# A gated recurrent block: W_i rounded in two parts, the gate projected right behind u, the convolution read from PSUM, and a small early read by ScalarE

**Profiler page.** How to read it: one execution, slowest core, us unless ns; L and a number is a source line. 1 busy time by engine, 2 the same in 40 slices (tenths; PEclk the granted TensorE clock), 3 DMA queues, 4 the chain that set the end, 5 groups by cost and what they waited for, 6 DMA issues and landing times.

```text
span 82.3 us, 996 instructions; the slowest of 8 cores (82.0 to 82.3 us)
## 1 busy us (share of the span) xinstructions
PE 76.2 (93%) x334; PEld 58.7 (71%) x334; DVE 71.8 (87%) x114; ACT 61.3 (74%) x85; POOL 15.1 (18%) x38
## 2 busy tenths in 40 slices
PE   2977899999999999999999999999999999999940
PEld 2976897444788888888864788888888874688810
DVE  0177899899999995999999999999999999999830
ACT  6015996979799649997999998999999999144000
POOL 4004007889896600000000000000000000000000
PEclk9999999999999999999999999999999999999999
DMA  0950800476672108960000000000000000000273
GB/s 8 275 163 7 304 14 3 124 215 158 266 201 57 71 0 222 216 244 22 0 0 0 0 8 0 0 0 0 0 0 0 0 0 0 0 0 0 113 269 127
DMA packets 3140, 6.36 MB, mean 77 GB/s; under 512 B 448, under 2 KB 704, under 8 KB 3136
## 3 DMA queue, kind: packets, MB, share of 16 engines
q1 hardware_dynamic: 3136, 6.31, 26.0%
HBM read 5.26 MB, written 1.05 MB: 77 GB/s over the span
## 4 chain that ended last, share of the span: by engine, by line
PE 79%; DVE 9%; DMA 4%; ACT 2%; issue 1%; DVEq 0%
PE psB L314 31%; PE psA L314 28%; PE psC L314 9%; PE psB L508 5%; PE psC L508 5%; DMA x_in<-x 4%; DVE stats L717 2%; DVE xk L767 2%; DVE xt_lo L750 2%; DVE xr L759 1%; PE psC L355 1%; ACT w_hi L557 1%; DVE xn L733 1%; ACT std L562 1%; ACT xt_hi L570 1%
## 5 line engine op out<-in xcount | busy, mean ns | idle before, releaser
L787 DVE SCALAR_TENSOR_TENSOR y<-u,par,y 128x512 f32<-128x512 f32 x18 | 12.6, 745 | 0.3 <-ACT y L590 0.3
L645 ACT ACT_TABLE_LOAD x9 | 11.5, 1283 | 0.9 <-PEq L1017 0.7
L314 PE MATMUL psA<-xt_hi,w_hi 128*128 128x256 f32 (+1 forms) x24 | 7.3, 373 | 0.0
L314 PE MATMUL psA<-y_hi,w_hi 128*128 128x512 f32 x18 | 7.1, 394 | 0.0
L314 PE MATMUL psA<-xt_lo,w_hi 128*128 128x512 f32 (+1 forms) x28 | 7.0, 343 | 0.0
L314 PE MATMUL psA<-y_hi,w_lo 128*128 128x512 f32 x18 | 7.0, 389 | 0.0
L314 PE MATMUL psB<-ident 128*128 128x128 f32 x28 | 5.3, 366 | 1.5 <-POOL minus_half L968 1.5
L314 PE MATMUL psA<-xt_hi,w_lo 128*128 128x256 f32 (+1 forms) x24 | 6.5, 340 | 0.0
L314 PEld LDWEIGHTS psB<-ident 128*128 128x128 f32 x28 | 5.0, 278 | 1.5 <-POOL minus_half L968 1.5
L717 DVE BATCH_NORM_STATS2 stats<-x_in 128x6 f32<-128x256 f32 x8 | 2.9, 414 | 3.0 <-DMA x_in<-x 3.0
L956 POOL TENSOR_SCALAR sp<-sp 128x3 f32<-128x3 f32 x6 | 5.3, 877 | 0.5
(11 more groups left out here) (134 smaller groups left out, 197.6 us busy)
## 6 DMA issues: line engine op xcount, KB each, us to landing
x_in<-x SPq DMA_DIRECT2D x4, 256.0 KB, 3.2
x_in<-x_t SPq DMA_DIRECT2D x2, 512.0 KB, 6.6
z<-weights SPq DMA_DIRECT2D x2, 384.0 KB, 4.3
w_full<-weights SPq DMA_DIRECT2D x3, 256.0 KB, 2.7
out_t<-acc SPq DMA_DIRECT2D x3, 256.0 KB, 2.4
a<-weights SPq DMA_DIRECT2D x1, 576.0 KB, 4.6
hb<-weights SPq DMA_DIRECT2D x1, 576.0 KB, 4.8
w_full<-weights SPq DMA_DIRECT2D x1, 384.0 KB, 4.1
```

The source lines that it names most:

```text
L314: return nc.tensor.matmul(dst, lhs, rhs, start=start, stop=stop)
L645: nc.scalar.activation(table_probe[:, 1 + n:2 + n], table_probe[:, 0:1], function)
L787: V.scalar_tensor_tensor(out=y[:, c, :], in0=u[:, c, at:at + T], scalar=pcol("conv_w", c * TAPS + n), in1=y[:, c, :], op0=ALU.mult, op1=AL ...
```

**Timings so far.**

| what | value |
|---|---|
| device time, median of 3 | 84.91 us (84.71 to 85.23) |
| span of the profiled execution, slowest core | 82.3 us (all cores 82.0 to 82.3) |
| TensorE busy | 76.2 us, 93% of the span |
| VectorE busy | 71.8 us, 87% |
| ScalarE busy | 61.3 us, 74% |
| GpSimd busy | 15.1 us, 18% |
| mean granted TensorE clock | 0.992 to 1.000 of full speed |

**Computes.**

```python
xn = layernorm(x)
# Hawk
gate, u = xn @ Wg.T, xn @ Wi.T                      # 256 -> 384
y  = causal_depthwise_conv(u, taps=4) + conv_b
ig, rg = sigmoid(y @ lru_Wi.T + bi), sigmoid(y @ lru_Wg.T + bg)
alpha = exp(-8 * softplus(lam) * rg)
h  = scan(h = alpha * h + sqrt(1 - alpha**2 + 1e-6) * ig * y)
a  = (gelu(gate) * h) @ Wo.T
# RWKV channel mix
xr, xk = mix(xn, shifted xn, mu_r), mix(xn, shifted xn, mu_k)
f  = sigmoid(xr @ W_r.T) * (relu(xk @ W_k.T)**2 @ W_v.T)
out = x + a + f
```

**Modification.**

- W_i is rounded and split in two parts, one for each 128 rows. TensorE makes the first pass of u between the two groups of transposes, where four dummy products stood.
- The gate of group A comes right behind u, ahead of k and r; u and gate have other PSUM tensors.
- u isn't copied to SBUF: the taps read it from PSUM, and GpSimd adds the three tokens that cross from A to B.
- For B the normalising moves from VectorE to ScalarE. So does the rounding of y, W_k and W_r. The rounding of xk and xr and the squares of alpha move the other way.
- The gelu of B comes after the last tanh. Two table loads go. GpSimd takes over one exponential.
- The last product finishes its first 128 channels earlier. ScalarE issues the last store, and at its start a read of 16 columns of W_i.

```diff
+                        if k == 0:
+                            pe.wait_ge(xn_ready[n], j - n * HALF + 1)
...
+                if n == 0:
+                    pe.wait_ge(w_hi_ready["Wi"], k + 1)
+                pe.wait_ge(xt_hi_ready, XT_STEP[n] + k + 1)
+                half_passes(n, w_hi, xt_hi, k, start=(k == 0))
...
@@ project_r(A)
+                    pe.wait_ge(gate_taken, 1)
...
@@ gate_product_as_y_comes
+                for c in range(LATE):
+                    pe.wait_ge(conv_tap[0][c], g + 1)
...
             transpose_half(0)
-            keep_warm(KEEP_WARM)
+            project_u_high(0, 0)
             transpose_half(1)
-            project_u_half(0)
-            project_u_half(1)
+            project_u_high(0, 1)
+            project_u_weight_low(0)
+            project_u_low(0)
+            project_u_high(1, 0)
+            project_u_high(1, 1)
+            project_u_weight_low(1)
+            project_u_low(1)
+            project_gate(A)
             project_k(A)
             project_r(A)
-            project_gate(A)
...
@@ ScalarE
+            nc.scalar.dma_start(wi_edge[:, :], stored("Wi")[:, 0:EDGE]).then_inc(edge_loaded, 16)
...
-            take_xt_high(0)
-            round_weight("Wi")
-            take_xt(0)
-            take_xt_high(1)
-            take_xt(1)
+            for k in range(KD):
+                take_xt_high(0, k)
+                round_weight_part("Wi", k)
+            for k in range(KD):
+                take_xt_high(1, k)
             round_weight("Wg")
-            preload_table(ACT.Exp, 1)
...
+            take_xt(0, half_tokens[0])
+            take_xt(1, half_tokens[1])
+            preload_table(ACT.Gelu, 1)
...
+                begin_y(A, c)
+            round_weight("lru_Wi")
+            gelu_gate_A()
+            high(A, 0)
+            high(A, 1)
             square_k(A)
...
+            act.wait_ge(outB_ready, len(end_parts))
+            nc.scalar.dma_start(out_groups[B][:, c, t], acc[B][:, c, t]).then_inc(out_stored, 16)
...
@@ VectorE
             variance(0, first)
+            tile_statistics(A, HALF)
+            reciprocal_deviation(0, half_tiles[0])
             normalise(0, A, first)
-            statistics(1, A, second)
+            statistics(1, A, second[1:])
...
-            split_weight("Wi")
+            for k in range(KD):
+                split_weight_part("Wi", k)
             split_xt(0, half_tokens[0])
...
             split_xt(1, half_tokens[1])
+            split_weight("Wg")
...
             mix_k(A)
-            mix_r(A)
...
+            take_u_tail(slice(0, KH - 1))
+            mix_r(A)
...
-            normalise(2, B, every)
...
+            V.tensor_copy(xk_hi[:, :, :], xk[:, :, :]).then_inc(xk_hi_ready, 1)
+            V.tensor_copy(xr_hi[:, :, :], xr[:, :, :]).then_inc(xr_hi_ready, 1)
...
+                V.scalar_tensor_tensor(out=y[:, c, late:T], in0=u_psum[:, c, 0:T - late],
...
+            for c in range(KH):
+                square_alpha_B(c)
```

More of the change, by code:

```diff
@@ L1 @@
+import math
 from contextlib import ExitStack
@@ L24 @@
 WARM_UP = 10
-KEEP_WARM = 4
+EDGE = 16
 LOG1P_TERMS = 7
@@ L96, in hawk_rwkv_block @@
         xt_psum = [psC, psB, psC]
[L97 to L103, removed]
+        u_psum = psA
+        gate_psum = psB
+        k_psum = [psC, psA]
+        r_psum = psB
+        ig_psum = [psA, psB]
+        rg_psum = [psB, psA]
+        v_psum = [psC[:, :, :], psA[:, 0:KD, :]]
         sb("to_the_next_512_bytes", [P, 96])
@@ L143, in hawk_rwkv_block @@
         rstd = sb("rstd", [P, TT])
+        minus_rstd = sb("minus_rstd", [P, TT])
+        shift = sb("shift", [P, TT])
+        u_tail = sb("u_tail", [P, KH, HALO])
+        carry = sb("carry", [P, HALO, KH, HALO])
         half_bi = sb("half_bi", [P, KH])
@@ L294, in _ @@
             sp_eng.wait_ge(gate_ready, 1)
+            load_weight("lru_Wg")
+            load_weight("Wo")
+            sp_eng.wait_ge(ig_ready[0], 1)
             load_weight("W_v")
[L296 to L301, removed]
+            sp_eng.wait_ge(xn_ready[0], HALF)
+            sp_eng.wait_ge(xn_ready[1], HALF)
+            sp_eng.dma_start(x_res[A], xt_groups[A]).then_inc(xres_loaded[A], 16)
+            sp_eng.wait_ge(xn_ready[2], TT)
+            sp_eng.dma_start(x_res[B], xt_groups[B]).then_inc(xres_loaded[B], 16)
             for c in range(KD):
@@ L357, in transpose_B, with half_passes, project_u_high, project_u_weight_low @@
                 last.then_inc(xt_ready, 1)
-            def project_u_half(n):
+            def half_passes(n, tile, rhs, k, start=False, stop=False):
                 t = half_tokens[n]
[L363 to L368, removed]
+                for c in range(KH):
+                    e = mm(u_psum[:, c, t], weight(tile, "Wi", k, c * P, (c + 1) * P), rhs[:, k, t],
+                           start=start, stop=stop)
+                    if stop and n == 1:
+                        e.then_inc(u_ready[c], 1)
+            def project_u_high(n, k):
                 if n == 0:
-                    pe.wait_ge(w_hi_ready["Wi"], 1)
+                    pe.wait_ge(w_hi_ready["Wi"], k + 1)
+                pe.wait_ge(xt_hi_ready, XT_STEP[n] + k + 1)
+                half_passes(n, w_hi, xt_hi, k, start=(k == 0))
+            def project_u_weight_low(n):
                 for k in range(KD):
[L373 to L378, removed]
+                    if n == 0:
+                        pe.wait_ge(w_lo_ready["Wi"], k + 1)
+                    half_passes(n, w_lo, xt_hi, k)
+            def project_u_low(n):
                 pe.wait_ge(xt_lo_ready, n + 1)
                 for k in range(KD):
-                    passes(w_hi, xt_lo, k, stop=(k == KD - 1))
+                    half_passes(n, w_hi, xt_lo, k, stop=(k == KD - 1))
             def project_u_B():
@@ L386, in project_u_B @@
                     pe.wait_ge(ig_taken[c], 1)
-                    product(u_psum[B][:, c, :], "Wi", c, xt_hi, xt_lo, xt_lo_ready if c == 0 else None, 3
+                    product(u_psum[:, c, :], "Wi", c, xt_hi, xt_lo, xt_lo_ready if c == 0 else None, 3
                             ).then_inc(u_ready[c], 1)
@@ L392, in project_gate @@
                     pe.wait_ge(w_lo_ready["Wg"], 1)
+                    pe.wait_ge(xt_taken, XT_A)
                 for c in range(KH):
-                    if g == A:
-                        pe.wait_ge(u_taken[c], 1)
-                    else:
+                    if g == B:
                         pe.wait_ge(rg_taken[c], 1)
-                    last = product(gate_psum[g][:, c, :], "Wg", c, xt_hi, xt_lo)
+                    last = product(gate_psum[:, c, :], "Wg", c, xt_hi, xt_lo)
                 last.then_inc(gate_ready, 1)
@@ L414, in project_k @@
                     else:
-                        last = product(k_psum[g][:, c, :], "W_k", c, xt_hi, xk_lo, xk_lo_ready if c == 0 else None, 1)
+                        last = product(k_psum[g][:, c, :], "W_k", c, xk_hi, xk_lo, xk_lo_ready if c == 0 else None, 1)
                 last.then_inc(k_ready, 1)
@@ L429, in project_r @@
                     if g == A:
-                        last = full_product(r_psum[g][:, c, :], "W_r", c, xr)
+                        last = full_product(r_psum[:, c, :], "W_r", c, xr)
                     else:
-                        last = product(r_psum[g][:, c, :], "W_r", c, xt_lo, xr_lo, xr_lo_ready if c == 0 else None, 1)
+                        last = product(r_psum[:, c, :], "W_r", c, xr_hi, xr_lo, xr_lo_ready if c == 0 else None, 1)
                 last.then_inc(r_ready, 1)
@@ L440, in gate_product_as_y_comes, with passes @@
             def gate_product_as_y_comes(g, dst, name, ready):
-                def passes(tile, k):
-                    for c in range(KH):
+                LATE = KH - 1
+                def passes(tile, k, channels):
+                    for c in channels:
                         mm(dst[:, c, :], weight(tile, name, k, c * P, (c + 1) * P), y_hi[:, k, :],
@@ L448, in gate_product_as_y_comes @@
                     pe.wait_ge(w_hi_ready[name], 1)
-                for k in range(KH - 1):
+                    pe.wait_ge(u_tail_ready, 1)
+                for c in range(LATE):
+                    pe.wait_ge(conv_tap[0][c], g + 1)
+                for k in range(LATE):
                     pe.wait_ge(y_hi_ready[k], g + 1)
-                    passes(w_hi, k)
+                    passes(w_hi, k, range(LATE))
                 if g == A:
                     pe.wait_ge(w_lo_ready[name], 1)
[L454 to L458, removed]
+                for k in range(LATE):
+                    passes(w_lo, k, range(LATE))
+                pe.wait_ge(conv_tap[0][LATE], g + 1)
+                if g == A:
+                    pe.wait_ge(u_tail_ready, 2)
+                for k in range(LATE):
+                    passes(w_hi, k, [LATE])
+                    passes(w_lo, k, [LATE])
+                pe.wait_ge(y_hi_ready[LATE], g + 1)
+                passes(w_hi, LATE, range(KH))
```

(190 more changed lines are left out.)

170 lines of the change are left out of this document (85 added, 85 removed).

**After the run.** The kernel now needs 12.1% more time.

| what | before | after |
|---|---|---|
| device time, median of 5 | 84.71 us (84.58 to 85.23) | 94.94 us (94.70 to 95.32) |
| ratio, 95% interval | | 1.121 (1.112 to 1.129) |
| span, slowest and quickest core | 82.3 and 82.0 us | 92.8 and 82.7 us |
| granted TensorE clock, by core | 0.992 to 1.000 | 0.838 to 0.998 |

The account below looks back on a forecast made before the run. The prediction took TensorE to bound the kernel, almost without a gap from 8.92 to 79.09 us. Its terms: 84.9 - 1.05 (front) - 0.1 (end) + 0.35 (waits) = 84.1 us, range 82.4 to 85.7.

Parts of the forecast that it names:

- time can come only from an earlier or denser start: Whole kernel: TensorE works almost gaplessly from 8.92 to 79.09 us, so gains need its start, or the last store.
- 1.05 us earlier: Front of TensorE: u ends and the gate starts at about 12.8 us, where k had started at 13.85.
- VectorE about 1.1 us lighter: VectorE in B and A: loses 4.21 us of roundings and normalising, gains 3.14 of roundings and squares.
- the strongest case for a loss: Last gating: VectorE arrives a microsecond later through squares and mixed-input split in its queue; TensorE waits, 85.8 us.
- Waits of 0.35 us net: Reordered work: r and input gate of A, taps and last gating of B wait longer, 0.35 us lost net.
- The end, 0.1 us: End of kernel: the last store no longer queues behind another issue, an estimated 0.1 us gained.
- The chance of 0.18 for slower: Whole kernel: chance 0.18 of slower by over 1%, beside 0.48 for faster and 0.34 for within 1%.

**Why the prediction was wrong.**

The prediction was 84.1 us, 82.4 to 85.7; measured were 94.94. Below, a pair is two neighbouring cores (0 and 1, 2 and 3, and so on), and it "fell" if the mean granted clock of both was under 0.86. The main cause of the slowdown is TensorE's clock: on one or two pairs of cores in each of five executions the granted clock went from 1.00 to 0.81 of 2.4 GHz at 12.3 to 13.2 us (in the profiled one) and stayed there. From the start of the gate of A to the end of the last output product such a core took 76.4 us (13.21 to 89.63); a core of the same change with four dummy products added, in an execution without a fall, took 66.3 us (13.34 to 79.64). The difference is 10.1 us. With the 0.5 us that the change loses without a fall (below), less 0.1 us of earlier start, it makes the 10.5 us between the spans of the slowest cores (92.8 and 82.3); the device times differ by 10.2.

The failed step is "time can come only from an earlier or denser start": it took the clock of before as given. The page before showed it at full speed in every slice, and the prediction had no case for another level. The change left 0.6 to 2.1 us of pause in front of the dense passes in place of four dummy products, and that was visible in the diff.

What the pause does is shown in part. Taken alone (the kernel before without its four dummies) it gave 21 cores of 56 a half-rate stretch (some 3 us at 0.50 of full speed), a cost of 0.84% (85.22 us), and not one fallen pair of 28. In the changed kernel and its variants that keep the pause, 60 of 128 pairs fell (47%), and in 52 of the others a core had a half-rate stretch; with the dummies back, ahead of the first pass of u or with TensorE's whole old front, 8 of 40 fell (20%). That points to a pause that makes the fall likelier once the rest of the change is there, but doesn't show it: the variants ran on several chips, and with the pause kept and loads held back 6 of 24 fell, as many as with the old front and no pause. What is shown is that the rest alone brings it: 8 pairs of 40, against 1 of 148 in the kernel before. Which part of the rest is open. A full-precision gate, loads held back, a 0.4 us wait ahead of the gate, and GpSimd's chain begun at 12.8 us each left falls in most executions; the gate moved behind u in the kernel before, and rounded passes for its k and r, brought none. Nor is the gate needed behind u: with GpSimd's chain late, the clock of one core fell at 12.3 us, 0.4 us ahead of its first gate pass. VectorE's and ScalarE's new order with its reads of PSUM at 9 to 12 us, the rounding of W_i in two parts and the small early read weren't tried alone.

The Trainium skill, TensorE: Matmul & The Clock Gate, section "Seeing it yourself", states that a peak-current limiter takes a whole die to 13/16 of the clock, 1.95 GHz, once three of its cores run dense matmuls. By that rule the level agrees with the 0.81 here, the reach does not: pairs of cores fell while the other pair of their die kept full speed (in one execution cores 2 and 3 at 0.84 beside cores 0 and 1 at 0.99 and 1.00), and the kernel before held full speed on all eight cores in 36 of 37 executions. The measurement decides.

Without the fall the change brings no gain either: 84.81 and 84.99 us with the dummies back, beside 84.36 of the kernel before on that chip, and 84.88 with the whole old front, beside 84.31. In the kernel after itself the cores whose clock stayed up (0.99 and more) have spans of 82.2 to 83.4 us, those of the kernel before 82.0 to 82.3 in its profiled execution. Point by point, on the slowest core of the 84.99 us execution:

- Front, "1.05 us earlier", with the gate at 12.8 us where k had stood at 13.85: 0.5 us came. The gate starts at 13.34, since W_g landed at 11.36 and its rounding and split came behind it. By the input gate all is gone (it starts at 25.21; before, the product ahead of it ended at 25.06): W_g, the mixed inputs and six taps are one VectorE queue, and r waited 0.4 us for its mixed input.
- "VectorE about 1.1 us lighter": its busy time fell by 0.8 us (71.8 to 71.0). But the last gating starts at 73.56 and not 72.47, 1.1 us later, as the strongest case for a loss had it (a last gating a microsecond later, TensorE waiting for it, 85.8 us). The reason given there, squares and splits ahead in VectorE's queue, holds in part: 0.6 us stands already where the scans of A end, ahead of the squares (the next operation starts at 57.51 for 56.94 us), and among the squares VectorE waited 0.5 us for ScalarE's last alpha. It cost 0.4 us (the last 18 passes took 4.46 for 4.09) and not the 0.9 of that case: until 75.1 us TensorE was at the output product ahead.
- "Waits of 0.35 us net" for reordered products: they took the 0.5 us of the front and 0.15 more by 25 us, and 0.37 at the end; 0.15 + 0.37 = 0.5 us is the measured loss without a fall (0.45 to 0.63).
- "The end, 0.1 us": nothing is seen of it. From the end of VectorE's last operation to the end of the span it is 82.9 - 80.4 = 2.5 us, before 82.3 - 79.9 = 2.4. The early read and the store weren't tried by themselves.
- The chance of 0.18 for slower, with its case at 85.8 us, missed the size by 9 us because all its cases were waits.

**What to carry to other kernels.**

Read the granted clock of every core before any wait: here a difference of 10 us with an unbroken TensorE was the clock, and it sat on as few as two cores of eight. Dummy products that fill a pause in front of dense work are part of the schedule (taking out four alone cost 0.84%), so a change that takes them out needs the clock of several executions, not one. When such a fall comes and goes between executions, count cores or pairs over executions; a single time tells nothing.

**What the runs showed of the hardware.**

- The granted clock has three levels here: full (2.4 GHz), 0.50 (1.2 GHz) for some 3 us on some of the cores that had paused for 1.1 us or more, and 0.81 that stayed to the end, up to 80 us. The Trainium skill, TensorE: Matmul & The Clock Gate, section "What's actually happening", names 1.2 GHz as the state of an idle array; the 0.50 after the pause agrees.
- The fall isn't tied to one kernel: the kernel before had it once in 37 executions (95.11 us), the kernel after in all five.
- Neighbouring cores fell together in all 68 fallen pairs of the changed kernels and the one of the kernel before.
- At 0.81, 18 rounded passes of 512 columns took 4.73 us for 4.09 (1.16 times), 8 full-precision ones 4.20 for 3.43 (1.22 times).
